# A head that also projects and ropes the first chunk of the next retention

## The edit

Where a retention follows a head (after L(0), L(2) and L(6)), the head now also does the first part of that retention: ScalarE splits its first two chunks and copies out and SiLUs its first chunk, VectorE subtracts and ropes, and TensorE runs the six projections in pairs around the two last groups of answers. The retention then leaves this out. The last answers of a pair of batches go to bank 7 instead of bank 0, and wait for the logits' eviction instead of for the eviction of the answers before. The functions `chunk_hi`, `take_half`, `silu_v`, `silu_q`, `chunk_lo`, `rope`, `decayed` and `project` move out of `retention` unchanged, but for the wait on `w_lo`, which moves into `project`.

```diff
+        coming = [ORDER[n + 1][1][0] if n + 1 < len(ORDER) and ORDER[n + 1][0] == "R" else None for n in range(len(ORDER))]
+        begun = lambda at: at > 0 and ORDER[at - 1][0] == "L"
...
 ScalarE, head:
-                    nc.scalar.copy(xeT[:, u % 2, :], bank[0 if u % 4 == 3 else 6]).then_inc(z_y, 1)
+                    nc.scalar.copy(xeT[:, u % 2, :], bank[7 if u % 4 == 3 else 6]).then_inc(z_y, 1)
...
                 transposed_out(second)
+
+                b = coming[at]
+                if b is not None:
+                    chunk_hi(b, 0)
+                    chunk_hi(b, 1)
                 gated(second, 1)
                 step(work)
+                if b is not None:
+                    take_half(b, 0, 0)
+                    take_half(b, 0, 1)
                 answered(second, 0)
+                if b is not None:
+                    take_half(b, 0, 2)
+                    take_half(b, 0, 3)
                 answered(second, 1)
+                if b is not None:
+                    silu_v(b, 0)
+                    silu_q(b, 0)
                 rest(work)
...
 VectorE, head:
                     for h in range(2):
                         gated(b, h)
                         step(work)
+                        if (b, h) == (first + 1, 0) and c is not None:
+
+                            chunk_lo(c, 0)
+                            chunk_lo(c, 1)
+                if c is not None:
+                    rope(c, 0, 0)
+                    rope(c, 0, 1)
                 rest(work)
+                if c is not None:
+                    decayed(c, 0)
...
 TensorE, head:
                 def answers(b, h):
                     u = 2 * b + h
                     pe.wait_ge(z_h, u + 1)
-                    if u:
+                    if u % 4 == 3:
+
+                        pe.wait_ge(r_ev[1], b + 1)
+                    elif u:
                         pe.wait_ge(z_y, u)
                     for t in range(HALF):
-                        ins = mm(columns(bank[0 if u % 4 == 3 else 6], t), columns(hm[:, u % 2, :], t), dns[:], start=True, stop=True)
+                        ins = mm(columns(bank[7 if u % 4 == 3 else 6], t), columns(hm[:, u % 2, :], t), dns[:], start=True, stop=True)
                     ins.then_inc(z_d, 1)
...
                 gate_and_up(second, 0)
                 gate_and_up(second, 1)
-                answers(second, 0)
-                answers(second, 1)
+                for part in range(3):
+
+                    for j in (2 * part, 2 * part + 1) if coming[at] is not None else ():
+                        project(coming[at], 0, j)
+                    if part < 2:
+                        answers(second, part)
...
 TensorE, retention:
-                for j in range(6):
-                    project(*chunks[0], j)
+                if not begun(at):
+                    for j in range(6):
+                        project(*chunks[0], j)
                 project(*chunks[1], 0)
                 project(*chunks[1], 1)
```

More of the change, by code:

```diff
@@ L797, in mixture, with chunk_hi, take_half, silu_v @@
                 rest(work)
+            def chunk_hi(b, i):
+                n, c = b * NT + i, CHUNK(i)
+                if i == 0:
+                    act.wait_ge(xT_in[b % 2], 16 * (b // 2 + 1))
+                if n >= 2:
+                    act.wait_ge(t_proj, 6 * (n - 1))
+                nc.scalar.copy(x_hi[:, n % 2, :], xTr[b % 2][:, c * P:(c + 1) * P]).then_inc(t_hi, 1)
+            def take_half(b, i, j):
+                n = b * NT + i
+                act.wait_ge(t_proj, 6 * n + j + 1)
+                if n:
+                    act.wait_ge(t_t, 4 * (n - 1) + (1, 3, 2, 4)[j])
+                    act.wait_ge(t_q, states(b, i) // 2)
+                nc.scalar.copy(rp[j // 2][:, (j % 2) * BANK:(j % 2 + 1) * BANK], bank[j % 2]).then_inc(t_raw, 1)
+            def silu_v(b, i):
+                n = b * NT + i
+                if n >= 2:
+                    act.wait_ge(t_o, n - 1)
+                for h in range(2):
+                    act.wait_ge(t_proj, 6 * n + 5 + h)
+                    nc.scalar.activation(rV[n % 2][:, h * BANK:(h + 1) * BANK], bank[h], ACT.Silu).then_inc(t_v, 1)
+            def silu_q(b, i):
+                n = b * NT + i
+                act.wait_ge(t_rope, 2 * n + 1)
+                if n >= 2:
+                    act.wait_ge(t_g, states((n - 1) // NT, (n - 1) % NT))
+                nc.scalar.activation(rQ[n % 2][:], rp[0][:], ACT.Silu).then_inc(t_q, 1)
+            def state_out(b, i, h):
+                act.wait_ge(t_g, states(b, i) + h + 1)
+                if b * NT + i:
+                    act.wait_ge(t_o, b * NT + i)
+                nc.scalar.copy(rS[(i + 1) % 2][:, h * BANK:(h + 1) * BANK], bank[5 + h]).then_inc(t_gs, 1)
             def head(first, at):
@@ L848, in head, with retention @@
                 answered(second, 1)
+                if b is not None:
+                    silu_v(b, 0)
+                    silu_q(b, 0)
                 rest(work)
-            def retention(batches):
+            def retention(batches, at):
                 chunks = [(b, i) for b in batches for i in range(NT)]
[L854 to L899, removed]
@@ L900, in retention @@
+                if not begun(at):
+                    chunk_hi(*chunks[0])
+                    chunk_hi(*chunks[1])
+                    for j in range(4):
+                        take_half(*chunks[0], j)
+                    silu_v(*chunks[0])
+                    silu_q(*chunks[0])
                 for m, (b, i) in enumerate(chunks):
@@ L947, in _ @@
                 else:
-                    retention(k)
+                    retention(k, at)
             rest(normed(B - 1, 0))
@@ L1340, in mixture, with chunk_lo, rope, decayed @@
                 rest(work)
+            def chunk_lo(b, i):
+                n, c = b * NT + i, CHUNK(i)
+                dve.wait_ge(t_hi, n + 1)
+                if n >= 2:
+                    dve.wait_ge(t_proj, 6 * (n - 1))
+                tt(x_lo[:, n % 2, :], xTr[b % 2][:, c * P:(c + 1) * P], x_hi[:, n % 2, :], ALU.subtract).then_inc(t_lo, 1)
+            def rope(b, i, k):
+                n, c = b * NT + i, CHUNK(i)
+                dve.wait_ge(t_raw, 4 * n + 2 * k + 2)
+                x = rp[k][:].rearrange("p (h d) -> p h d", h=H)[:, :, 0:ROPE]
+                pairs = lambda v: v.rearrange("p h (i two) -> p h i two", two=2)
+                swapped = pairs(x)[:, :, :, ::-1]
+                sn = sin[:, c, :].rearrange("p (i two) -> p i two", two=2).unsqueeze(1).to_broadcast([P, H, ROPE // 2, 2])
+                link(tt(pairs(rsn), swapped, sn, ALU.mult))
+                link(tt(x, x, cos[:, c, :].unsqueeze(1).to_broadcast([P, H, ROPE]), ALU.mult))
+                tt(x, x, rsn, ALU.add).then_inc(t_rope, 1)
+                dve.wait_ge(t_rope, 2 * n + k + 1)
+            def decayed(b, i):
+                n, c = b * NT + i, CHUNK(i)
+                dve.wait_ge(t_v, 2 * n + 2)
+                nc.vector.tensor_scalar(rV[n % 2][:], rV[n % 2][:], decay[:, c:c + 1], None, ALU.mult).then_inc(t_vs, 1)
+            def causal_part(b, i, h):
+                n = b * NT + i
+                dve.wait_ge(t_a, 2 * n + h + 1)
+                if n:
+                    dve.wait_ge(t_o, n)
+                tt(rA[:, h * BANK:(h + 1) * BANK].rearrange("p (h k) -> p h k", h=HB),
+                   bank[product_bank[h]].rearrange("p (h k) -> p h k", h=HB),
+                   causal[:].unsqueeze(1).to_broadcast([P, HB, P]), ALU.mult).then_inc(t_am, 1)
+            def retained(b, i):
+                c = CHUNK(i)
+                dve.wait_ge(t_o, b * NT + i + 1)
+                if i == 0:
+                    if b < 2:
+                        dve.wait_ge(s_out[b], 16 * (B // 2))
+                    else:
+                        dve.wait_ge(ret_out[b % 2], 16 * (b // 2))
+                nc.vector.tensor_scalar(ret[b % 2][:, c, :], bank[7][:, 0:D], undecay[:, c:c + 1], None,
+                                        ALU.mult).then_inc(t_od, 1)
             def head(first, at):
@@ L1360, in head @@
                 work = beside("L", first) if first else second_back
+                c = coming[at]
                 for b in (first, first + 1):
@@ L1422, in retention @@
+                if not begun(at):
+                    chunk_lo(*chunks[0])
+                    chunk_lo(*chunks[1])
+                    rope(*chunks[0], 0)
+                    rope(*chunks[0], 1)
+                    decayed(*chunks[0])
                 for m, (b, i) in enumerate(chunks):
@@ L1681, in mixture, with project @@
                         ranks(1, RANKS_M[key][n - first])
-            def head(first):
+            def project(b, i, j):
+                n = b * NT + i
+                if 6 * n + j >= 2:
+                    before_j = (j - 2) % 6
+                    m = n if j >= 2 else n - 1
+                    if before_j >= 4:
+                        pe.wait_ge(t_v, 2 * m + before_j - 3)
```

(114 more changed lines are left out.)

## The program it belongs to

```python
def retention(X_Q, W_Q, W_K, W_V, gn_weight, gn_bias):        # H = 8 heads of 128, ROPE_DIM = 64
    Q = rope(scores(X_Q, W_Q)); K = rope(scores(X_Q, W_K)); V = scores(X_Q, W_V)
    Q, K, V = silu(Q), silu(K), silu(V)
    D = where(diff >= 0, GAMMA ** diff, 0.0)                  # diff = query position - key position
    A = swapaxes(einsum('bhqc,bhkc->bhqk', Q, K) * D, -2, -1)
    return group_norm((A @ V).sum(axis=1)) * gn_weight + gn_bias

def second_mixture(x):                                        # 32 experts, the best 4 of each token
    scores = softmax(x @ Wg); weights, indices = top_k(scores, 4)
    y = sum over the chosen experts of weight * swiglu(x, W1[e], W2[e], W3[e])
    z = (silu(x @ Ws1) * (x @ Ws3)) @ Ws2                     # the shared expert
    return y + z
```

## Where the time went without the edit

| | before |
|---|---|
| median of 3 runs | 1866.33 us (1864.54 to 1867.73) |
| profiled execution, own time | 1868.15 us |
| span of the profile | 1866.3 us |
| TensorE busy | 1648.3 us (88%) |
| GpSimd busy | 1049.3 us (56%) |
| VectorE busy | 1111.9 us (60%) |
| ScalarE busy | 962.6 us (52%) |
| chain that ended last, by engine | PE 40%, POOL 32%, DVE 10%, issue 10%, DMA 4%, ACT 3% |
| mean granted TensorE clock | 0.942 |

### One profiled run, no edit

The page is one execution under the profiler, slowest core; times in us unless marked ns, Lnnn a source line. Parts: engine busy times, 40 slices in busy tenths (PEclk is TensorE's granted clock), DMA queues, the critical chain, the costliest instruction groups (busy, mean ns, idle before and its releaser), DMA issues.

```text
span 1866.3 us, 33368 instructions
## 1 busy us (share of the span) xinstructions
PE 1648.3 (88%) x11440; PEld 1448.5 (78%) x11440; DVE 1111.9 (60%) x2756; ACT 962.6 (52%) x1685; POOL 1049.3 (56%) x918
## 2 busy tenths in 40 slices
PE   6999998998998899998887798999959789989967
PEld 4777777776787688888767787898958779889866
DVE  4555754554676687555646656957635455656635
ACT  3555552365664545345635545556635356656634
POOL 0000770187486058757780018777788888888860
PEclk9999998999998999999888998999979999999989
DMA  4433446636242102684346665222159964353430
GB/s 135 168 119 119 155 132 183 195 87 188 86 134 75 57 32 87 165 183 99 100 126 201 179 179 109 55 69 89 63 113 249 224 133 79 57 112 46 79 52 12
DMA packets 245841, 220.47 MB, mean 118 GB/s; under 512 B 20784, under 2 KB 215728, under 8 KB 245680
## 3 DMA queue, kind: packets, MB, share of 16 engines
q0 software_dynamic: 64128, 63.75, 16.7%
q1 hardware_dynamic: 95632, 87.47, 15.9%
q10 hardware_dynamic: 85920, 67.12, 11.3%
HBM read 102.38 MB, written 115.88 MB: 117 GB/s over the span
## 4 chain that ended last, share of the span: by engine, by line
PE 40%; POOL 32%; DVE 10%; issue 10%; DMA 4%; ACT 3%; ACTq 0%; SPq 0%; POOLq 0%; DVEq 0%
POOL yk L607 22%; POOL rows_in L566 9%; PE psum L1534 5%; PE psum L1545 5%; PE psum L1638 5%; PE psum L1767 3%; PE psum L1596 2%; PE psum L1662 2%; PE psum L1757 2%; PE psum L1627 2%; PE psum L1704 2%; PE psum L1793 1%; DMA xe<-rows_in 1%; PE psum L1746 1%; PE psum L1786 1%
## 5 line engine op out<-in xcount | busy, mean ns | idle before, releaser
L607 POOL DMA_INDIRECT yk<-rows_out,slots x384 | 583.0, 1518 | 225.1 <-issue 115.8
L566 POOL DMA_INDIRECT rows_in<-sc,slots x384 | 403.5, 1051 | 118.0 <-issue 88.4
L907 ACT ACTIVATE qT<-psum 128x512 f32<-128x512 f32 x256 | 140.1, 594 | 144.5 <-PE psum L1757 139.8
L1401 DVE TENSOR_TENSOR v<-psum,causal 128x512 f32<-128x512 f32 x128 | 87.7, 690 | 203.9 <-PE psum L1767 203.9
L869 ACT COPY xT<-psum 128x512 f32<-128x512 f32 x256 | 144.7, 592 | 103.6 <-PE psum L1748 97.3
L1757 PE MATMUL psum<-ident,xT 128*128 128x128 f32 x1024 | 142.5, 285 | 62.5 <-ACT qT L907 62.3
L1746 PE MATMUL psum<-w_hi,x_hi 128*128 128x512 f32 x384 | 171.6, 447 | 16.1 <-DVE x_lo L1377 9.8
L1757 PEld LDWEIGHTS psum<-ident,xT 128*128 128x128 f32 x1024 | 121.9, 146 | 78.2 <-issue 71.4
L1638 PE MATMUL psum<-gu,xeT 128*128 x928 | 160.9, 319 | 0.0
L1748 PE MATMUL psum<-w_hi,x_lo 128*128 128x512 f32 x384 | 155.1, 404 | 0.0
L773 ACT COPY xeT<-psum 128x512 f32<-128x512 f32 x116 | 67.9, 585 | 167.8 <-PE psum L1627 167.4
(11 more groups left out here) (182 smaller groups left out, 3415.5 us busy)
## 6 DMA issues: line engine op xcount, KB each, us to landing
xe<-rows_in SPq DMA_DIRECT2D x116, 264.0 KB, 3.6
rows_out<-ye ACTq DMA_DIRECT2D x116, 256.0 KB
rows_in<-gu SPq DMA_DIRECT2D x44, 480.0 KB
sc<-d_xn POOLq DMA_DIRECT2D x32, 256.0 KB, 3.3
rows_in<-sc,slots POOLq DMA_INDIRECT x384
yk<-rows_out,slots POOLq DMA_INDIRECT x384, 3.5
rows_in<-gu SPq DMA_DIRECT2D x11, 432.0 KB, 6.1
xa<-L_attn_X SPq DMA_DIRECT2D x8, 512.0 KB, 5.0
```

The lines of the kernel that those rows point to most:

```text
L566: nc.gpsimd.indirect_dma_start(rows_in[layer][part_h], bass.IndirectOffsetOnAxis(ap=slots[layer][b][:, j:j + 1], axis=0), sc[at][:, t, :], ...
L607: nc.gpsimd.indirect_dma_start(back_place(layer, b)[:, t, :], None, rows_out[layer][part_of(b)], bass.IndirectOffsetOnAxis(ap=slots[layer] ...
L907: nc.scalar.activation(dst[:, h * BANK:(h + 1) * BANK], bank[2 + j % 2], ACT.Silu).then_inc(t_tT, 1)
```

## Expected

TensorE's waits bound the kernel early, passing to GpSimd through mixtures' stored rows; GpSimd's gathers set the end. Two transitions saving 3.6 and 3.0 us, the third nothing, took 6.6 off 1866.3: 1859.7 us, between 1855.5 and 1864.5.

## Timing with the edit

Run time stayed within half a per cent, down by 0.48%.

| | before | after |
|---|---|---|
| median of 8 runs | 1869.58 us (1864.54 to 1872.43) | 1859.68 us (1856.83 to 1863.47) |
| ratio | | 0.9952, 95% interval 0.9936 to 0.9967 |
| profiled execution, own time (span) | 1868.15 us (1866.3) | 1863.47 us (1861.6) |
| TensorE busy | 1648.3 us | 1642.8 us |
| GpSimd busy | 1049.3 us | 1056.5 us |

The change makes the kernel faster by 0.48% (0.33% to 0.64%), some 9 us of 1869.58; the two medians differ by 9.90 us. The two profiled spans differ by 4.7 us only: the profiled execution of after happens to be the slowest of its eight.

The account below looks back on a forecast made before the run.

Parts of the forecast that it names:

- The sum of the forecast: 3.6 us from the first head-to-retention transition plus 3.0 us from the second: 6.6 us off 1866.3 us.
- The third transition: Head-to-retention handover after 1108.80 us, beside GpSimd's gathers: claimed to save nothing.
- The path reaches the end through the mixtures' stored rows: GpSimd idles 16.89 us before 826.23 and 129.34 us before 1108.80 for those stores; savings before 826 reach the end whole.
- When the first projection can start: After gate-and-up: at about 470.9, 4.4 us earlier, in the first transition; about 623.2, 3.8 us earlier, in the second.
- What the interleaved answers give back: Answers in the line from projection to ropes cost about 0.8 us per transition, in the second with a VectorE router step.
- The two transitions: Handovers from head to retention after gate-and-up ends at 470.76 and 622.17: net savings 3.6 and 3.0 us.
- The clock, "a little more": Shorter idle time before the retention may leave TensorE's clock higher, for a little more saving; no size given.
- The way to the other side: ScalarE's early copy waits for a late reloaded batch, delaying SiLU some 2 us per head: 1870 us; slower overall 0.06.

## Looking back

### Why the prediction was right, and where its terms were off

**The cause.** Faster was forecast, by 6.6 us; it came out at about 9. The main cause is the early start of the first chunk in the two heads that stand on the path. With both of them alone, and the third left as before, the kernel took 0.9954 of its former time (0.9938 to 0.9969), the same as with the whole change (0.9952); with the first alone 0.9967, with the second alone 0.9979, and the product of these two is 0.9946. It acts in two ways: the new order of the instructions saves some 5 to 6 us, and TensorE's granted clock is higher, which is worth some 3 to 4 more. The sum of the forecast holds the order alone.

**The hit to a tenth of a microsecond was luck.** 1859.7 us was forecast and 1859.68 measured, but the forecast took its 6.6 us off 1866.3, the median of three runs of the kernel before; the median of its eight runs is 1869.58, and 9.90 us came off that. As a ratio 0.9965 was forecast, just inside the measured interval (0.9936 to 0.9967).

**The third transition saves nothing.** The prediction said so, because GpSimd's gathers set the end from 1108 us on. Right: with that transition alone the retention's first transposes came 3.4 us earlier after the head's start, and the time was 1.0003 of before (0.9988 to 1.0017).

**The path reaches the end through the mixtures' stored rows.** Right as far as the second of GpSimd's two long waits for them: they ended 9.29 and 10.95 us earlier, after 9.12 us had been saved in the stretch of the two heads and their retentions. Behind that wait the traced execution lost 6.2 us again, so it is the timed runs, with 9.90 us between the medians, that show the saving at the end, and not the trace.

**When the first projection can start.** Forecast at once after the head's last gate-and-up in the first head, and at about 1.0 us after it in the second, behind the router's work on VectorE. Measured 0 and 1.07 us, in place of 4.60 and 4.84. Right.

**What the interleaved answers give back.** Forecast 0.8 us in each head, for one group of answers. This term was mis-sized: it is about 1.7. Both groups of answers, of 1.05 us each, stand between the first projection and the first roped transposes, and TensorE is busy for 7.64 of the first transition's 8.12 us. From projection to transposes it is 8.16 us in both heads after the change. At the whole clock it was 6.49 us before, in the second head, and 6.42 in the first head of the kernel that changes the second transition alone. In the trace of the kernel before, the first head shows 7.70, since its projections took up to 0.63 us each at half clock. So only 0.46 us seem given back there, against 1.67 in the second head. The two transitions saved 4.18 and 2.10 us in the traces, where 3.6 and 3.0 were forecast, and the sum, 6.3, is near the 6.6 by luck of the clock. With the first transition at the whole clock on both sides it is 10.88 - 8.12 = 2.76, and the sum is 4.9.

**The clock, "a little more".** This was the other mis-sized term: it stood in the sum with nothing. In the timed executions the mean granted clock is 0.942 in the kernel before, in the one with the third transition alone and in the one with the changed bank alone; 0.944 with the first or the second transition alone; and 0.945 to 0.946 in the three kernels with both. At the same clock, 0.945 to 0.946, nine executions of the kernel before took 1865.5 us in the mean, and eight with both transitions changed (whole change or these two alone) 1859.7. That is 5.8 us less, where the means of all executions (56 and 18) differ by 9.2. The remaining 3.4 us, an estimate from these few executions, go with the clock.

Part of it lies in the transitions themselves. In eight traces each of the two transitions was left unchanged four times. Of these eight, four ran at a clock of 0.86 and took 12.2 to 12.3 us, and four at the whole clock and took 10.9 to 11.3. The eight changed ones all ran at the whole clock. Elsewhere the place where the clock falls changes from trace to trace. In the trace of after the second retention took 113.03 in place of 117.41 us with the same instructions, at 0.98 in place of 0.94, and the first head lost 1.49 us at 0.77 in place of 0.84. That retention took 115.5 to 117.4 us in each of the other seven kernels traced, two of them with both transitions changed. Over the whole stretch of the two heads and their retentions the clock was 0.91 to 0.92 in the three kernels without either transition, 0.92 and 0.93 with one, and 0.94, 0.95 and, with the answers ahead of all projections, 0.93 with both, for 301 to 302, 296.9, and 291.9, 289.6 and 296.0 us. One trace for each kernel stands behind these last numbers.

The rows show what goes ahead of such a fall. Before the change TensorE waited 1.79 us for the split ahead of the first retention, with another wait of 0.77 us just before, and the table of windows then has the clock at half (1.2 of 2.4 GHz):

```profile
474.00:476.00 2.00, 0.64 (x2) 0.62 (x3) 0.49 (x2) 0.69 (x3) 0.00 (x0) 0.91 0.75 245
476.00:478.00 2.00, 2.00 (x6) 1.51 (x5) 0.00 (x0) 0.59 (x1) 0.00 (x0) 0.50 0.83 324
```

After the change that wait is gone and the clock is 1.00 throughout the transition. The Trainium skill, page "TensorE: Matmul & The Clock Gate", section "HAM oscillation — how this bites in real kernels", describes gaps between bursts of matmuls that send the array back to half rate. The trace agrees in the first transition (0.50 after the gap); in the second a like wait of 1.84 us left the clock at 1.00, so a gap of this size does not always cost it.

**The way to the other side.** ScalarE's early copy could have waited for the reloaded batch and held up the head's last SiLU. It did not: in the first head it ran at 470.01, and the last SiLU at 471.23, as soon as TensorE had its input; in the second at 617.39 and 618.51.

**What stays open.** From the third head to the end the traced execution of after took 766.04 us against 759.85 before and 757.5 to 763.0 in the other six kernels; GpSimd was busy 582.54 us in it against 577.48. The timed runs show a loss there neither as a rule nor ruled out. Why the clock fell after some of the waits ahead of the projections and not after others is not shown. What part of the gain the interleaving gives is also open: with the answers ahead of all projections the ratio was 0.9958 (0.9941 to 0.9974).

### What to carry to other kernels

Where one stage hands over to the next, look at the first operands of the next stage: if they depend only on data that were ready long before, their preparation can fill the waits of the stage that ends, and it is worth doing only at the handovers that stand on the path (here two of three). Price a handover from the end of the last common instruction to the first one of the steady loop, and count all that the new order puts into that line (here two groups of answers, not one). Compare stretches at the same granted clock: 12.30 and 10.88 us for the same unchanged transition were two clocks, not two amounts of work. Saved waits on TensorE can be worth more than their length: here 5.8 us at equal clock came with some 3.4 more from a higher granted clock.

### What the runs showed of the hardware

The same instructions of the first head, up to the end of its gate-and-up, took 20.83 us at a clock of 0.84 before the change and 22.32 us at 0.77 after it, and 19.14 us at 0.91 in the kernels with the first or the second transition alone. None of them changes TensorE's order there, and its idle time in this stretch is 2.76 us in all four traces. One trace of such a stretch is uncertain by some 3 us for the clock alone, half of what the whole change was forecast to bring.
